# Attention scores computed in 64x32 tiles of TensorE in place of 64x128

## What was changed

The scores of one step are computed by eight matmuls in place of two: for each of the four groups of 32 keys and each of the two heads, 64 rows by 32 columns of the array. Each still streams 512 queries. The results stand in the same places of PSUM, and the semaphore is raised by the last of the eight.

```diff
--- before.py
+++ after.py
@@ -1040,12 +1040,15 @@
                         k0 = (p % 2) * T + kt * 128
                         q0 = (p % 2) * OT + qblk * 512
                         o0 = (j % 2) * 1024
-                        t.matmul(ps_s[:, o0:o0 + 512], kb[0:64, k0:k0 + 128],
-                                 qb_[0:64, q0:q0 + 512], start=True, stop=True,
-                                 tile_position=(0, 0))
-                        t.matmul(ps_s[:, o0 + 512:o0 + 1024], kb[64:128, k0:k0 + 128],
-                                 qb_[64:128, q0:q0 + 512], start=True, stop=True,
-                                 tile_position=(64, 0)).then_inc(s_done, 1)
+                        for i in range(4):
+                            for r in range(2):
+                                c0 = o0 + 512 * r
+                                ins = t.matmul(
+                                    ps_s[32 * i:32 * i + 32, c0:c0 + 512],
+                                    kb[64 * r:64 * r + 64, k0 + 32 * i:k0 + 32 * i + 32],
+                                    qb_[64 * r:64 * r + 64, q0:q0 + 512], start=True,
+                                    stop=True, tile_position=(64 * r, 32 * i))
+                        ins.then_inc(s_done, 1)
 
                     def pv(j):
                         p, kt = j // 128, j % 32
```

## What the kernel has to compute

```python
def _L0_attn_ref(x, Wq, bq, Wk, bk, Wv, bv, Wo, bo):
    q = (x @ Wq.T + bq).reshape(b, l, H, HD).transpose(0, 2, 1, 3)
    ...
    q = _apply_rope(q, cos, sin)
    k = _apply_rope(k, cos, sin)
    scale = 1.0 / np.sqrt(HD)
    scores = jnp.einsum('bhsd,bhed->bhse', q, k) * scale
    attn = jax.nn.softmax(scores, axis=-1)
    out = jnp.einsum('bhse,bhed->bhsd', attn, v)
    out = out.transpose(0, 2, 1, 3).reshape(b, l, e)
    return out @ Wo.T + bo

x = x + _L0_attn_ref(_layernorm(x, axis=-1), ...)
x = x + _L0_ffn_ref(_layernorm(x, axis=-1), ...)
```

## The kernel as it stood

| | |
|---|---|
| time, median of 3 runs | 1677.67 us (1677.58 to 1677.68) |
| profiled execution: its own time | 1674.78 us |
| profiled execution: span of the slowest core | 1673.2 us |
| TensorE matmuls (PE) busy | 1576.2 us (94%), 18007 matmuls |
| TensorE weight loads (PEld) busy | 616.4 us (37%), 18007 loads |
| ScalarE (ACT) busy | 1420.6 us (85%) |
| VectorE (DVE) busy | 892.9 us (53%) |
| exp, L1215, ScalarE | 1024 of 1121 ns |
| score matmuls, L1043 and L1046 | 2 x 1024, 386 and 388 ns each |
| pv matmuls, L1060 | 4096, 390 ns each |
| chain that ended last | PE 78%, ACT 5%, DVE 3% |

### Its profile

How to read it: one execution, slowest core, us unless ns; L and a number is a source line. 1 busy time by engine, 2 the same in 40 slices (tenths; PEclk the granted TensorE clock), 3 DMA queues, 4 the chain that set the end, 5 groups by cost and what they waited for, 6 DMA issues and landing times.

```text
span 1673.2 us, 46266 instructions; the slowest of 8 cores (1664.4 to 1673.2 us)
## 1 busy us (share of the span) xinstructions
PE 1576.2 (94%) x18007; PEld 616.4 (37%) x18007; DVE 892.9 (53%) x1446; ACT 1420.6 (85%) x1457; POOL 184.9 (11%) x240
## 2 busy tenths in 40 slices
PE   3879999999999999999999999888998999999999
PEld 2542243233234224333323432222334445445444
DVE  5865746654674764466475456313458443443443
ACT  5759999999999999999999999998984775685670
POOL 0231000000000100000000010025002012012200
PEclk9989999999999999999999999999999999999999
DMA  9725214323331432432332171173229347139913
GB/s 273 231 61 109 68 46 99 93 68 81 86 92 41 105 78 56 90 93 66 72 94 74 40 143 46 41 240 109 74 77 216 72 109 144 50 91 195 217 52 151
DMA packets 75859, 173.38 MB, mean 104 GB/s; under 512 B 9600, under 2 KB 29440, under 8 KB 74624
## 3 DMA queue, kind: packets, MB, share of 16 engines
q1 hardware_dynamic: 48960, 113.53, 21.0%
q0 software_dynamic: 26688, 56.90, 20.3%
HBM read 146.54 MB, written 33.03 MB: 107 GB/s over the span
## 4 chain that ended last, share of the span: by engine, by line
PE 78%; ACT 5%; DVE 3%; issue 2%; DVEq 2%; DMA 1%; ACTq 1%; SPq 0%
PE ps_m L1060 17%; PE ps_m L1043 16%; PE ps_x L291 16%; PE ps_m L929 10%; PE ps_m L898 9%; PE ps_m L1071 6%; ACT pp L1215 4%; PE ps_m L912 1%; PE ps_x L803 1%; PE ps_x L286 1%; DMA x2scr<-XT 1%; DVE wsum L1347 1%; DVEq L1329 1%; DVEq L1316 1%; DVE otile L1265 0%
## 5 line engine op out<-in xcount | busy, mean ns | idle before, releaser
L1215 ACT ACTIVATE pp<-ps_m,biasM 128x1024 bf16<-128x1024 f32 x1024 | 1092.7, 1121 | 31.8 <-PE ps_m L1046 28.2
L1043 PE MATMUL ps_m<-qb,kb 64*128 64x512 bf16 x1024 | 395.0, 386 | 22.8 <-ACT pp L1215 16.7
L1060 PE MATMUL ps_m<-pp,vb 128*32 128x512 bf16 x4096 | 398.6, 390 | 5.7 <-DVE oraw L1247 5.6
L1046 PE MATMUL ps_m<-qb,kb 64*128 64x512 bf16 x1024 | 397.0, 388 | 0.0
L1043 PEld LDWEIGHTS ps_m<-qb,kb 64*128 64x128 bf16 x1024 | 94.6, 92 | 394.4 <-issue 394.3
L291 PE MATMUL ps_x<-XT,wqk 128*32 128x512 bf16 x2688 | 216.4, 382 | 4.5 <-DVE raw L326 4.5
L1071 PE MATMUL ps_m<-pp,mats 128*32 128x512 bf16 x2048 | 200.3, 380 | 0.1
L1060 PEld LDWEIGHTS ps_m<-pp,vb 128*32 128x32 bf16 x4096 | 100.2, 93 | 224.2 <-issue 224.1
L929 PE MATMUL ps_m<-prep,vb 128*128 128x512 bf16 x768 | 173.8, 384 | 0.2
L326 DVE TENSOR_SCALAR raw<-ps_x,cols 128x512 bf16<-128x512 f32 x89 | 66.7, 750 | 149.7 <-PE ps_x L291 149.7
L1536 POOL DMA_DIRECT2D prep<-qwT_in x96 | 50.9, 531 | 817.4 <-DVE prep L1317 810.4
(11 more groups left out here) (146 smaller groups left out, 1700.0 us busy)
## 6 DMA issues: line engine op xcount, KB each, us to landing
prep<-sT_in SPq DMA_DIRECT2D x96, 256.0 KB
XT<-rows_in POOLq DMA_DIRECT2D x48, 512.0 KB, 8.7
xt<-x_in SPq DMA_DIRECT2D x32, 512.0 KB, 7.3
prep<-qwT_in POOLq DMA_DIRECT2D x96, 128.0 KB, 4.1
w_bf<-wout SPq DMA_DIRECT2D x48, 256.0 KB, 4.1
swb<-raw SPq DMA_DIRECT2D x168, 64.0 KB, 2.2
XT<-x_in SPq DMA_DIRECT2D x16, 512.0 KB, 6.3
x2scr<-XT SPq DMA_DIRECT2D x16, 512.0 KB, 3.4
```

What stands on the lines that cost most here:

```text
L1043: t.matmul(ps_s[:, o0:o0 + 512], kb[0:64, k0:k0 + 128], qb_[0:64, q0:q0 + 512], start=True, stop=True, tile_position=(0, 0))
L1046: t.matmul(ps_s[:, o0 + 512:o0 + 1024], kb[64:128, k0:k0 + 128], qb_[64:128, q0:q0 + 512], start=True, stop=True, tile_position=(64, 0)).t ...
L1060: t.matmul(ps_o[32 * i:32 * i + 32, :], vb[:, v0 + 32 * i:v0 + 32 * i + 32], pp[:, h0:h0 + 512], start=(kt == 0), stop=(kt == 31), tile_po ...
L1215: s.activation(pp[:, (j % NPB) * 1024:(j % NPB) * 1024 + 1024], ps_s[:, (j % 2) * 1024:(j % 2) * 1024 + 1024], AF.Exp, bias=biasM[:, p % 2 ...
```

## Expected

TensorE was taken to set the pace for six of eight head pairs, at 1.083 us a step. About 0.02 us more on some 896 steps, +18 us less what stalls absorb, gave 1694 us, range 1595 to 1712.

## On the chip

Slower: a run takes 1.8% more time than it did.

The changed kernel takes 1708.03 us (1707.87 to 1709.64), the kernel before 1677.67 us. The ratio is 1.0183, with a 95% interval of 1.0163 to 1.0203: slower by 30 us, clear of the noise; whether by less or more than 2% the interval leaves open. All times and ratios here are of executions at the usual clock: some others, of either kernel, ran longer with a lower clock on one die.

The account below looks back on a forecast made before the run.

Parts of the forecast that it names:

- The gaps around the scores stay, since the rows still change from 128 to 64: Attention stage on TensorE: both 0.10 us gaps, before and after the scores, stay because the row size still changes there.
- The rival in which the gap comes from the columns alone, at about 1600 us: Gaps around the scores vanish, steps fall to ScalarE's 1.005 us, at most 84 us less; faster was given 0.33.
- Six more tiles add about 0.02 us a step: Score group on TensorE: tiles start some 3 to 4 ns apart, so six more before the gap add about 0.02 us.
- +18 us, less what stalls absorb: Attention stage: about 0.02 us more on some 896 steps that TensorE sets gives +18 us, reduced by what stalls absorb.

## Review

### Why the prediction was right in its direction and too small in its size

**The main cause.** The slower time has two parts, both in the attention stage, which grew by 26.9 us (1128.9 to 1155.8, median of the cores). First, the score group now starts eight tiles ahead of a change of tile size and not two: the undisturbed step grew from 1.0795 to 1.0968 us, worth 12.6 to 15.5 us over the stage. Second, 6144 more loads and matmuls make TensorE stop in the middle of its work for its own instructions, worth some 11 to 14 us as what the steps leave over. Added up in the traces, such stops are 14.1 us on a core (median) where they were 1.4 us. With nearly as many extra instructions (5632 loads and matmuls) put into pv and den, and the scores left as they were, the stage grew by 10.4 us, only 2.4 of it in the steps, and the stops were 8.4 us.

**"The gaps around the scores stay, since the rows still change from 128 to 64": right.** pv follows the scores after 0.34 us (0.32 before), the scores follow the last strip after 0.32 us as before, where groups of one tile size follow at 0.22 us. With the scores in 128x32 tiles, at the changed kernel's count of instructions and streamed columns, both distances were 0.22 us, and the stage was 1083.6 us. With the scores in whole 128x128 tiles the gaps were the full 0.10 us each, though only the columns changed. So either side of the tile is enough, and the two costs don't add up. The Trainium skill (TensorEngine Tiling (Array Packing), Key Properties) says that a change of tiling mode drains TensorE; these runs agree in that each change costs time, and give the price here: 0.10 us a change, about as long as a load (89 to 103 ns). The loads show the same: between groups of one size they start 0.21 us ahead of their matmuls, behind a change of size only together with them.

**"The rival in which the gap comes from the columns alone, at about 1600 us": wrong, and rated as the less likely.** The price is for a change of size as such. Had the gaps gone, the steps would have reached ScalarE's 1.005 us, but the run in which they did took 1636.25 us and not 1600, since waits that aren't part of a step stay and the stops for instructions grew to 36.6 us on a core.

**"Six more tiles add about 0.02 us a step": right, from a rough reading.** Measured 0.0173 us. With four tiles of 64x32, half of the scores, the step was 1.0837 us; with eight it is 1.0968: 3.3 ns a tile. Against two tiles of 64x128 the 32-column load also saves 3 ns (89 and 92 ns). The Trainium skill (TensorE: Matmul & The Clock Gate, Measured speedup vs the span model) counts about 4 ns for each further tile of a pack; the traces show 3.3. Four tiles of 64x64 seemed to refute this, with a step of 1.096 us, until their load of 103 ns was counted in.

**"+18 us, less what stalls absorb": the step that failed.** The steps gave 12.6 to 15.5 us, so this term was fair, if a little large: it counted 896 steps at TensorE's pace, where some 765 of 1024 took more than 1.04 us before. But nothing was absorbed; stops were added, and no term stood for them. On all eight cores TensorE stops in the scores of the third pair's ninth step, between the fifth and the sixth tile of a score group, for 1.70 to 5.53 us, where the kernel before had waits of 0.42 to 1.96 us. On the slowest core the granted clock is 0.50 for the 5 us after it. Since no semaphore stands there, what is missing is the next instruction. The traces of the instruction queue bear this out. The queue brings 48 packets more (197, before 149) for 12288 more loads and matmuls, which is 256 of them in a packet. In the long stop of the slowest core no packet arrives from 411.9 to 423.7 us; one ends at 424.6 us, and TensorE goes on 1.4 us later. Of the 63 gaps of more than 0.6 us inside groups, on all cores, 61 end 1.2 to 1.8 us after such a packet; by chance it would be 9%. These packets share the DMA engines with data: the DMA share in that stop is 1.00. With the projection weights' loads for later pairs cut to a sixteenth and TensorE's instructions unchanged, the median of the stop fell from 2.66 to 0.60 us, the third pair from 147.6 to 144.5 us, and all stops of the stage from 14.1 to 7.4 us. So about half of the stops come from this traffic. What delays the packets of the other half was not shown. The forecast of 1694 us came out 14 us below the measured 1708 us, about what this missing term is worth.

**The spread of the cores.** The stage explains 26.9 of the 30 us. The cores now lie further apart (1693.8 to 1706.4 us, before 1664.4 to 1673.2), and the metric is the slowest one. The cores whose stop was longest are those with the longest stage: 5.53 and 4.99 us of stop, stages of 1160.7 and 1159.3 us. The clock adds to it: the slowest core spent 17.8 us of the stage at the half clock (10.1 before), the median core 11.8 us (8.5 before).

### What to carry to other kernels

Look in the timeline for the distance between the starts of matmul groups: where it is longer only beside one kind of group, compare the tile sizes, for a partial match (same columns, other rows) buys nothing. Cutting a matmul into more tiles costs some ns a tile (3.3 here) ahead of each change of size, and its instructions also have to be brought in. In a kernel with tens of thousands of them on one engine, a change that adds 6144 loads and matmuls needs a term of its own, which an average step doesn't show: here it was about half of what the stage lost. It can be looked for in the trace: gaps inside a group of matmuls that end a fixed time after a packet of the instruction queue.

### What was not expected of the hardware

- The load of a 64x64 tile takes 103 ns, longer than that of a 64x128 tile (92 ns) and of a 64x32 tile (89 ns), and its matmuls of 512 columns last 400 ns against 386 and 387 ns. Behind a change of size these 11 ns fit what the step took more, 0.0165 us with two tiles more.
- TensorE can stop inside a run of instructions that wait for nothing, for up to 5.53 us, and a stop of 4.99 us was followed by 5 us at a granted clock of 0.50. It went on 1.4 us after a packet of its instruction queue had arrived, and so did nearly all shorter stops.
- Cutting pv and den into halves of 256 queries, with twice the loads and matmuls, lengthened the step by only 0.0027 us: loads between groups of one tile size are hidden even behind 256 columns.
